# A residual block of three convolutions: the halves of two bank pairs interleaved on TensorE

**Profile.** The page is one execution under the profiler, slowest core; times in us unless marked ns, Lnnn a source line. Parts: engine busy times, 40 slices in busy tenths (PEclk is TensorE's granted clock), DMA queues, the critical chain, the costliest instruction groups (busy, mean ns, idle before and its releaser), DMA issues.

```text
span 426.6 us, 11773 instructions
## 1 busy us (share of the span) xinstructions
PE 321.2 (75%) x5344; PEld 121.7 (29%) x5344; DVE 311.7 (73%) x483; ACT 233.1 (55%) x225; POOL 89.8 (21%) x154
## 2 busy tenths in 40 slices
PE   0001010649999999999999999999999999997970
PEld 0000000516243333333332433332333324333420
DVE  5968999794398589767867985897678679556144
ACT  1499994504253844774376538447643765474524
POOL 0013294106033103403040331024030400100000
PEclk9999999988999999999999999999999999999895
DMA  8999000000000040004003100400130031004004
GB/s 304 423 429 424 41 0 2 2 0 2 3 2 4 2 198 3 2 35 167 2 3 124 78 2 2 200 2 2 39 163 3 2 138 65 2 3 198 2 2 197
DMA packets 4177, 34.80 MB, mean 82 GB/s; under 512 B 608, under 2 KB 768, under 8 KB 1280
## 3 DMA queue, kind: packets, MB, share of 16 engines
q1 hardware_dynamic: 4128, 34.06, 19.5%
HBM read 17.28 MB, written 16.78 MB: 80 GB/s over the span
## 4 chain that ended last, share of the span: by engine, by line
PE 62%; DVE 16%; POOL 8%; ACT 6%; issue 5%; DMA 1%; DVEq 0%; SPq 0%; POOLq 0%
PE ring L769 42%; PE ring L805 12%; POOL scaled L441 4%; PE ring L775 4%; DVE amax L571 3%; DVE bn_c L639 3%; PE ring L728 2%; DVE qpad L616 2%; ACT hpad L296 2%; ACT apad L283 2%; ACT hpad L291 2%; PE gathered_in L721 1%; DVE bn_x L629 1%; DVE xs L623 1%; DVE bn_x L539 1%
## 5 line engine op out<-in xcount | busy, mean ns | idle before, releaser
L639 DVE BATCH_NORM_STATS2 bn_c<-ring 128x6 f32<-128x512 f32 x128 | 82.8, 689 | 64.9 <-PE ring L775 64.1
L769 PE MATMUL ring<-hpad,own 64*32 64x512 f32 x512 | 67.5, 597 | 3.1
L769 PE MATMUL ring<-apad,own 64*32 64x512 f32 x512 | 67.3, 595 | 3.1
L775 PE MATMUL ring<-hpad,own 64*32 64x512 f32 x512 | 67.5, 597 | 0.0
L775 PE MATMUL ring<-apad,own 64*32 64x512 f32 x512 | 67.3, 595 | 0.0
L775 PE MATMUL ring<-apad,side 64*32 64x512 f32 x512 | 66.3, 587 | 0.0
L769 PE MATMUL ring<-hpad,vert 64*32 64x512 f32 x512 | 66.3, 587 | 0.0
L775 PE MATMUL ring<-hpad,side 64*32 64x512 f32 x512 | 66.3, 587 | 0.0
L769 PE MATMUL ring<-apad,vert 64*32 64x512 f32 x512 | 66.3, 587 | 0.0
L320 ACT COPY apad<-ring 128x1024 f32<-128x1024 f32 x32 | 32.2, 1006 | 57.6 <-DVE bn_c L639 57.6
L320 ACT COPY hpad<-ring 128x1024 f32<-128x1024 f32 x32 | 32.5, 1017 | 49.9 <-DVE bn_c L639 49.9
(11 more groups left out here) (97 smaller groups left out, 457.9 us busy)
## 6 DMA issues: line engine op xcount, KB each, us to landing
xs<-x_dram SPq DMA_DIRECT2D x8, 2048.0 KB, 9.8
out_dram<-xs SPq DMA_DIRECT2D x14, 1024.0 KB, 4.3
out_dram<-xs SPq DMA_DIRECT2D x4, 512.0 KB, 2.9
xs<-w_dram SPq DMA_DIRECT2D x1, 288.0 KB, 3.2
const<-const_dram SPq DMA_DIRECT2D x1, 164.0 KB, 3.1
xs<-w_dram SPq DMA_DIRECT2D x1, 36.0 KB, 3.0
bias<-bias_dram SPq DMA_DIRECT2D x1, 0.5 KB, 2.9
```

Source lines behind the costliest of these rows:

```text
L639: ins = nc.vector.bn_stats(bn[s][:, u * UBANKS + h, :], ring[:, (FIRST[v] + u) % SLOTS, h, :])
L769: nc.tensor.matmul(bank_out(u, v, hp, C * (2 * px + py), C), wv[q0:q0 + 64, v - 1, px, py, :], window(tile, u * UBANKS + hp, dy, 0, q0, 64 ...
L775: ins = nc.tensor.matmul(bank_out(u, v, hx, C * (2 * px + py), C), ws[q0:q0 + 64, v - 1, px, py, :], window(tile, u * UBANKS + hx, 0, dx, ...
```

**Timings so far.**

- time, median of 3 runs: 428.11 us (427.35 to 428.74)
- profiled execution, its own time: 428.7 us
- profiled execution, span: 426.6 us
- TensorE busy: 321.2 us (75%)
- VectorE busy: 311.7 us (73%)
- ScalarE busy: 233.1 us (55%)
- GpSimd busy: 89.8 us (21%)
- mean granted TensorE clock: 0.977 of full speed
- chain that ended last: PE 62%, DVE 16%, POOL 8%, ACT 6%

**Computes.**

```python
def reference(x, L0_conv_weight, L0_conv_bias, L1_conv_weight1, L1_conv_weight2):
    # quantise per tensor to [-127, 127], 3x3 convolution, scale back, add the bias
    x = x + _L0_conv_ref(_gn(x), L0_conv_weight, L0_conv_bias)
    # kern = einsum(w, PSI) is a 3x3 filter, of which the kernel uses five taps
    # h = leaky(instance_norm(conv(image, kern1))); leaky(instance_norm(conv(h, kern2)))
    x = x + _L1_conv_ref(_gn(x), L1_conv_weight1, L1_conv_weight2)
    return x
```

**Change tried.** The pairs are no longer worked one by one. With F for a first half and S for a second half, the order was F0 S0 F1 S1 F2 S2 F3 S3, and is now F0 F1 S0 F2 S1 F3 S2 S3, in both fp32 convolutions. The gather of the c2 statistics of the image before stood between F0 and S0 of c1, and now stands between F1 and S0. The gather of the x1 statistics of the next image stood between F2 and S2 of c2, and now stands between F2 and S1. The wait for a ring slot and for the input rows still stands ahead of each first half. Apart from this, two stages that had each their copy of the same mask now share one.

```diff
-    masks = np.concatenate([np.kron(gn_mask, plain), np.kron(gn_mask, plain),
-                            np.kron(in_mask, plain), np.kron(in_mask, plain)], axis=1)
+    masks = np.concatenate([np.kron(gn_mask, plain), np.kron(in_mask, plain)], axis=1)
...
-            pairs = [0]
-
-            def conv_pair(v, t, u, gather_mid=None):
+            def first_half(v, t, u):
 
                 tile, ready = (apad[t % 2], a_ready) if v == 1 else (hpad, h_ready)
                 wait_slot(v, t, u)
                 pe.wait_ge(ready, 4 * t + u + 1)
-                pairs[0] += 1
                 half_taps(v, u, tile, 0, False, True, False)
                 half_taps(v, u, tile, 0, True, False, False).then_inc(crossed, 1)
-                if gather_mid is not None:
-                    gather(*gather_mid)
-                pe.wait_ge(crossed, pairs[0])
+
+            def second_half(v, t, u):
+
+
+                tile = apad[t % 2] if v == 1 else hpad
+                pe.wait_ge(crossed, UNITS * (2 * t + v - 1) + u + 1)
                 half_taps(v, u, tile, 1, False, False, False)
                 half_taps(v, u, tile, 1, True, False, True).then_inc(conv_done[v], 1)
 
+            def conv(v, t, gather_early=None, gather_late=None):
+
+
+                first_half(v, t, 0)
+                first_half(v, t, 1)
+                if gather_early is not None:
+                    gather(*gather_early)
+                second_half(v, t, 0)
+                first_half(v, t, 2)
+                if gather_late is not None:
+                    gather(*gather_late)
+                second_half(v, t, 1)
+                first_half(v, t, 3)
+                second_half(v, t, 2)
+                second_half(v, t, 3)
...
                 if now:
-                    conv_pair(1, t, 0, gather_mid=("c2", t - 1) if before else None)
-                    for u in range(1, 4):
-                        conv_pair(1, t, u)
+                    conv(1, t, gather_early=("c2", t - 1) if before else None)
...
                 if now:
-                    conv_pair(2, t, 0)
-                    conv_pair(2, t, 1)
-                    conv_pair(2, t, 2, gather_mid=("x1", t + 1) if after else None)
-                    conv_pair(2, t, 3)
+                    conv(2, t, gather_late=("x1", t + 1) if after else None)
```

More of the change, by code:

```diff
@@ L104, in conv_block_kernel @@
         vert12 = sb("vert12", [P, 2, 2, 2, C], F32)
-        const = sb("const", [P, 2 * P + 6 * (GN_MEMBERS + IN_MEMBERS)], F32)
+        const = sb("const", [P, 2 * P + 3 * (GN_MEMBERS + IN_MEMBERS)], F32)
         bias = sb("bias", [P, 1], F32)
@@ L156, in conv_block_kernel @@
         gather_w = {s: const[:, 0:P] if s in ("x", "x1") else const[:, P:2 * P] for s in STAGES}
[L157 to L160, removed]
+        mask_at = {"x": 2 * P, "x1": 2 * P, "c1": 2 * P + 3 * GN_MEMBERS, "c2": 2 * P + 3 * GN_MEMBERS}
+        mask = {s: const[:, mask_at[s]:mask_at[s] + 3 * members[s]].rearrange("p (j e) -> p j e", e=3) for s in STAGES}
         small_in = sem("small_in")
```

**Outcome.** The edit saved 3.4% of the run time.

The changed kernel took 413.62 us as a median (413.31 to 414.91), against 428.43 us for the kernel before on the same chip: a ratio of 0.9663, 95% interval 0.9634 to 0.9692. That is 14.8 us faster. The profiled executions span 426.6 and 411.4 us, a difference of 15.2 us.

The account below looks back on a forecast made before the run. TensorE was taken to set the pace where the change acts: 10.8 us and 8.4 us saved, less 0.8 for slots, 5 for later gathers and 1 for the last image, gives 428.1 - 12.4 = 415.7 us, range 409.5 to 421.5.

Parts of the forecast that it names:

- The main cause: Middle of each fp32 pair on TensorE: a 0.33 us bubble in each of 64 pairs, 21 us in all, removed.
- that of the last image: Last image, where no fp16 convolution covers the delay of the statistics: takes back 1 us.
- this wait: Gather of c2's statistics inside c1, waiting for VectorE's spread behind rounding: about 0.8 us, said to stay.
- Second convolution: Bubbles removed in the second fp32 convolutions: 8 x 1.35 = 10.8 us saved.
- First convolution: Bubbles removed in the first fp32 convolutions: 8 x 1.05 = 8.4 us saved, before slot waits.
- ring slots: Halves that need a slot early may wait 0.1 us each: takes back 0.8 us.
- The later gather in the fp16 convolution: c1's last statistics begin about 1.1 us late; gather waits about 0.7 us, seven take back 5 us.
- the new order would put halves ahead of ring slots: Rival: 1.5 us slot waits in 16 convolutions, 24 us against 21, 431 us; slower by over 0.3% had chance 0.03.
- VectorE and ScalarE would keep up wholly: Rival: all 21 us of bubbles saved with no delay elsewhere, 407 us; no chance of its own given.

**Why the prediction was right, and where its terms were off.**

Here c1 and c2 are the first and the second fp32 convolution of an image, each four pairs of PSUM banks, each pair two halves; a period is c1, the next image's fp16 convolution, and c2.

**The main cause holds.** The forecast was that in the middle of each pair of banks TensorE waits for results it has only just issued, 0.33 us a time (a bubble), and that another pair's half put there removes the wait: 415.7 us, within 409.5 to 421.5. The kernel went from 428.43 to 413.62 us. With the new order kept and only the waits for the half directly before put back, it took 424.01 us: 10.4 of the 14.8 us gone, the weight loads waited 50 times for 51.7 us in all, to the number what the kernel before shows, and c2 took 15.34 us, as before, instead of 14.27. The lengths in the trace show where 0.33 us comes from: a matmul is 0.61 us long while the next group starts 0.43 us after it, so a wait for its result lays bare 0.18 us of its end, and about 0.15 us more pass until the next one starts. The profile models the ends of matmuls, so that the split is an estimate; the 0.33 us is read from starts alone. The Trainium skill ("TensorE: Matmul & The Clock Gate", Step-by-step: what each phase is for) says that the drain of one matmul overlaps the fill of the next, so that only an isolated one pays it; the rows agree, with lengths of 0.61 us at steps of 0.43 us.

**The number came out nearer than the terms.** The forecast took 12.4 us off. The lengths of the convolutions in the two profiled executions fell by 16.5 us in all. The total shows less, 14.8 us, mainly because the first c1 began 1.4 us later in the changed kernel (103.35 instead of 101.91 us), after work that is the same in both. Against the forecast's terms c2 gave 1.9 us less, c1 2.0 us more, and the cost of the late gather in the fp16 convolution was 3.7 us smaller, that of the last image 0.2 us smaller. That the first two cancel is luck, and so is the late start, which brought the total nearer to 415.7 us. The range would have held without it: 428.4 - 16.5 = 411.9 us.

**A smaller part of the gain is the place of a gather.** A small matmul in c1, which gathers the statistics of c2 of the image before, stood behind the first half of the first pair and waited there for VectorE: it cost 1.12 us over a plain step, of which a gather without a wait takes 0.46. In the pair-by-pair kernel, with only that matmul moved to the middle of the second pair, c1 took 15.45 instead of 16.12 us: 0.67 us of the 2.0 us that a period lost (39.03 to 37.03). The waits for TensorE's own results, taken out on top of that, are worth the other 1.33: 1.07 in c2, 0.48 in c1, less 0.21 in the fp16 convolution. In the changed kernel itself the gather's wait is mostly back (0.93 us over a plain step against 1.12), since the waits taken out bring TensorE to it sooner, while the statistics of the shorter c2 come 18.2 us after its start, even a little later than before (17.65). The forecast put this wait at 0.8 us and let it stay; it was 0.66 us and became 0.47. The two parts don't simply add.

**Second convolution: oversized.** The forecast took 1.35 us off each of eight, for four bubbles. Seven of them have a gather in the middle of a pair, and there the step was 0.91 us before and 0.90 after: the gather costs 0.48 us over the plain 0.43 us whether or not a bubble stood there. Only three bubbles a convolution went, 1.07 us; the eighth, without a gather, gave 1.4. In all 8.9 us instead of 10.8. The forecast had the means to see it: it knew of 50 waits in the weight loads and of gathers in the other 14 pairs, and still counted 64 bubbles.

**First convolution: undersized.** The forecast took off 8 x 1.05 us, less 0.8 for ring slots (PSUM banks that ScalarE has to free first): 7.6 us. Measured were 1.4 in the first, which has no gather and so four bubbles, and 1.13 in each of six (three bubbles, 0.19 us at the gather, less a slot wait of 0.1 us). The last was worth 1.4 (three bubbles, 0.4 us at the gather) ahead of the delay that is priced below. In all 9.6 us.

**The later gather in the fp16 convolution: oversized, and the largest miss.** The forecast said that VectorE would begin c1's last statistics about 1.1 us late, and that the gather would wait 0.7 us longer, 5 us in all. VectorE was 1.0 us behind, but it had been 0.2 us behind before, and the result had then lain ready for 0.67 us when TensorE came to the gather. Of the 0.8 us of new delay this slack took up all but about 0.2. The fp16 convolution grew by 0.21 us (7.57 to 7.78) in six of seven images, 1.3 us in all. The slack between a result's arrival and its reader has to be taken off a delay before it is priced. The last image has no fp16 convolution in between: there TensorE waited 2.88 us for the statistics instead of 2.07, a loss of 0.8 us where the forecast had 1.

**What holds c1's gather.** The forecast named VectorE's rounding, which stands ahead of c2's last statistics. With the two last roundings moved behind those statistics the gather's wait fell away: c1 took 14.52 instead of 14.98 us and the kernel 409.13 us.

**The rivals.** That the new order would put halves ahead of ring slots and cost 1.5 us in each convolution: the one such wait, ahead of c1's second first half, is 0.1 us. That VectorE and ScalarE would keep up wholly, which gave 407 us: that sum has 64 bubbles where 50 were open, and VectorE did not keep up, as c1's last statistics and c2's spread show. The order in c2 alone is where a longer wait does come: 439.08 us. With c2 shorter, its statistics still come some 18 us after its start, and with one first half ahead of the gather instead of two, TensorE stands idle for 2.25 us in each c1 from the second to the seventh image, and its clock falls to half after five of these six waits.

**What stays open.** The clock-keeping matmuls, the same 60 in each kernel, took between 3.44 and 6.20 us ahead of the last convolution, at granted clocks from 1.00 to 0.53, and those ahead of the first 4.8 to 6.0 us. The length of the wait ahead of them doesn't decide it: after 2.88 us of waiting the granted clock was 0.66 in the changed kernel, 1.00 with the roundings moved and 0.53 with the new order in c1 alone. Executions of one kernel differ in the same way: with the gather's place alone changed two took 423.57 and 424.50 us at a mean granted clock of 0.98 and four 426.29 to 426.93 us at 0.972. So a total can move by 2 to 3 us, which is as much as the gain of that run, and the lengths of c1 and c2 say more than the totals. Why a kernel falls on one or the other wasn't tried.

**What to carry to other kernels.**

A wait of an engine for its own last result costs little once and much when it stands in every tile; another tile's independent work in its place removes it without a new buffer, if slots and inputs are ready for it that much sooner. Changing when one stage ends moves every reader of its statistics: here the same reordering gave -9.7 us in the first convolution alone, +10.6 in the second alone and -14.8 in both. So take each forecast delay against the slack that its reader has, and look for work (here two roundings) that can step behind the result that is waited for.

**What the runs showed of the hardware.**

- With the new order in the second fp32 convolution alone, a wait of 2.25 us on TensorE, in a run of dense matmuls, was followed by half the clock in five of six periods: groups 0.85 us apart instead of 0.43 through the next half, a granted clock of 0.54 there, at a price of 1.7 us a time. These are the two levels of 1.2 and 2.4 GHz; after the wait for the same gather in the changed kernel, 0.40 us by its row, the groups stayed 0.43 us apart. The Trainium skill ("TensorE: Matmul & The Clock Gate", What's actually happening) says that the throttled clock is the default and that activity releases it; the rows agree, with 0.54 in the half behind the wait and 1.00 in the matmuls after it. So the wait that this order brought cost almost twice its own length (2.25 + 1.7 us).
- A gather (one 128x128 matmul of 12 or 24 fp32 columns) between two halves costs 0.46 to 0.48 us over the plain step of 0.43 us, with no wait for its data, and it hides a wait for TensorE's own result of 0.33 us that would stand there.
